# The x tile's transposes moved from slot 6 to slot 7, behind a value unit, and cut into pairs over 64 rows

### What is the reference?

```python
# B=8, Nq=512, Nkv=1024, D=256, 16 heads of 64
def _L0_xattn_ref(x, context, mask, Wq, Wkv, Wout, b_out):
    q = x @ Wq.T
    kv = context @ Wkv.T
    k, v = jnp.split(kv, 2, axis=-1)
    ...
    sim = jnp.einsum('bhid,bhjd->bhij', q, k) * SCALE
    sim = jnp.where(mask[:, None, None, :], sim, max_neg)
    attn = jax.nn.softmax(sim, axis=-1)
    out = jnp.einsum('bhij,bhjd->bhid', attn, v)
    out = out.transpose(0, 2, 1, 3).reshape(B, Nq, HEADS * DIM_HEAD)
    return out @ Wout.T + b_out
...
x = x + _L0_xattn_ref(_layernorm(x, axis=-1), ctx_1024, mask, Wq, Wkv, Wout, b_out)
x = x + _L0_ffn_ref(_layernorm(x, axis=-1), ...)
```

### Which lines change?

The x tile's unit moves from slot 6 to slot 7. In slot 7 the value unit has just written columns 0 to 255 of both banks of `m_ps`; the x tile is now transposed into columns 256 to 383 of both. The two 128x128 transposes become four, each of 64 rows: rows 0 to 63 of `x_n` go into bank 0, rows 64 to 127 into bank 1. ScalarE's copy to `x_t` moves from slot 7 to slot 8, where it stands ahead of the copy of the value unit, and puts the four blocks in order through its access patterns. `taken_before` of slot 8 waits for both copies.

```diff
-X_UNIT = 6
+X_UNIT = 7
...
+        def x_cols(c):
+
+            return slice(KEYS + c * DH, KEYS + (c + 1) * DH)
+
+        def turn_tile(pe):
+
+            for c in range(DC):
+                for r in range(HALVES):
+                    rows_of = slice(r * DH, (r + 1) * DH)
+                    last = pe.transpose(m_ps[:, r, x_cols(c)], x_n[rows_of, c * P:(c + 1) * P], ident[rows_of, rows_of])
+            return last
+
+        def turned_tile():
+
+            return m_ps[:, :, KEYS:KEYS + DC * DH].rearrange("p r (c q) -> p r c q", c=DC)
...
                     if s == X_UNIT and valid(at, 1):
                         wait_step(pe, x_normed, at, 1, 2)
-                        for c in range(DC):
-                            last = pe.transpose(m_ps[:, 1, c * P:(c + 1) * P], x_n[:, c * P:(c + 1) * P], ident[:])
-                        last.then_inc(unit["x"], 1)
+                        turn_tile(pe).then_inc(unit["x"], 1)
...
                     if s == X_UNIT + 1 and valid(at, 1):
                         wait_step(act, unit["x"], at, 1, 2)
                         wait_step(act, tile_stored, at, 16 * 3, 16 * 3)
-                        act.activation(x_t[:], m_ps[:, 1, 0:D], ACT.Copy).then_inc(done["x"], 1)
+                        act.activation(x_t[:].rearrange("p (c r q) -> p r c q", c=DC, r=HALVES), turned_tile(), ACT.Copy).then_inc(done["x"], 1)
```

### What did one profiled run look like?

The page is one execution under the profiler, slowest core; times in us unless marked ns, Lnnn a source line. Parts: engine busy times, 40 slices in busy tenths (PEclk is TensorE's granted clock), DMA queues, the critical chain, the costliest instruction groups (busy, mean ns, idle before and its releaser), DMA issues.

```text
span 1938.7 us, 58789 instructions
## 1 busy us (share of the span) xinstructions
PE 1870.5 (96%) x23772; PEld 1411.9 (73%) x23772; DVE 1390.1 (72%) x2885; ACT 1410.5 (73%) x2496; POOL 1516.5 (78%) x1401
## 2 busy tenths in 40 slices
PE   2899999999999999999999999999999999988998
PEld 2677777777777777777777777777777777756997
DVE  4567777777776776777777777677677777667886
ACT  2677877777777877787777777787778777756775
POOL 1677888778777987788877877798778887767886
PEclk7999999999999999999999999999999999999999
DMA  5532433234333433243323333343324333200110
GB/s 153 137 73 66 121 86 96 76 84 96 98 96 99 108 80 95 69 121 86 95 77 83 97 92 102 99 108 81 93 70 121 86 93 79 68 33 33 56 45 33
DMA packets 151592, 168.85 MB, mean 87 GB/s; under 512 B 77814, under 2 KB 100598, under 8 KB 151068
## 3 DMA queue, kind: packets, MB, share of 16 engines
q1 hardware_dynamic: 151276, 164.97, 32.9%
q0 software_dynamic: 48, 0.13, 0.1%
HBM read 63.33 MB, written 17.83 MB: 42 GB/s over the span
## 4 chain that ended last, share of the span: by engine, by line
PE 93%; DVE 2%; ACT 1%; issue 1%; POOL 1%; DMA 0%; SPq 0%; DVEq 0%; POOLq 0%; ACTq 0%
PE m_ps L794 28%; PE m_ps L864 24%; PE s_ps L848 14%; PE t_ps L832 14%; PE s_ps L849 5%; PE s_ps L943 3%; PE t_ps L973 1%; PE t_ps L974 1%; PE m_ps L955 1%; PE s_ps L937 1%; DVE x_n L1183 1%; PE m_ps L923 1%; DVE s_ps L1152 1%; PE t_ps L964 0%; ACT probs L1055 0%
## 5 line engine op out<-in xcount | busy, mean ns | idle before, releaser
L755 POOL TENSOR_SCALAR probs<-probs,rinv 128x1024 f32<-128x1024 f32 x512 | 597.5, 1167 | 303.8 <-DVE rinv L1159 299.5
L1152 DVE CUSTOM_DVE_ANT_0 s_ps<-s_ps,mask_bias 128x1024 f32<-128x1024 f32 x512 | 630.1, 1231 | 143.2 <-PE s_ps L849 129.7
L1055 ACT ACTIVATE probs<-s_ps,low 128x1024 f32<-128x1024 f32 x512 | 568.1, 1110 | 1.6 <-DVE low L1152 1.5
L864 PE MATMUL m_ps<-pt,v_sb 128*64 128x512 f32 x2048 | 470.9, 602 | 0.0
L848 PE MATMUL s_ps<-k_hi,q_both 64*128 64x512 f32 x1024 | 443.1, 433 | 4.6 <-POOL k_lo L760 2.8
L849 PE MATMUL s_ps<-k_hi,q_both 64*128 64x512 f32 x1024 | 443.3, 433 | 0.0
L1121 DVE COPY pt<-t_ps 128x512 f32<-128x512 f32 x512 | 350.0, 684 | 107.7 <-PE t_ps L832 98.3
L832 PEld LDWEIGHTS t_ps<-ident,probs 64*128 64x128 f32 x8192 | 311.6, 139 | 114.1 <-issue 108.7
L832 PE MATMUL t_ps<-ident,probs 64*128 64x64 f32 x8192 | 344.0, 224 | 8.4 <-DVE pt L1121 6.2
L1026 ACT ACTIVATE pt<-t_ps 128x512 f32<-128x512 f32 x512 | 306.3, 598 | 59.5 <-PE m_ps L864 44.1
L864 PEld LDWEIGHTS m_ps<-pt,v_sb 128*64 128x64 f32 x2048 | 136.4, 137 | 262.1 <-issue 261.6
(11 more groups left out here) (141 smaller groups left out, 3824.0 us busy)
## 6 DMA issues: line engine op xcount, KB each, us to landing
q_both<-q_both SPq DMA_DIRECT2D x128, 256.0 KB, 3.8
wq_both<-wq_both SPq DMA_DIRECT2D x64, 256.0 KB, 5.0
wk_both<-wk_both SPq DMA_DIRECT2D x128, 128.0 KB, 3.2
wv_both<-wv_both SPq DMA_DIRECT2D x64, 256.0 KB, 4.2
raw_w<-in_wq SPq DMA_DIRECT2D x32, 256.0 KB, 5.0
raw_w<-in_wk SPq DMA_DIRECT2D x32, 256.0 KB, 4.2
raw_in<-in_ctxT SPq DMA_DIRECT2D x32, 256.0 KB, 4.6
raw_w<-in_wv SPq DMA_DIRECT2D x32, 256.0 KB, 3.6
```

Of the source, the lines that this page charges most:

```text
L755: pool.tensor_scalar(tile, tile, rinv[:, t:t + 1], 1.0, ALU.mult, ALU.mult).then_inc(normed, 1)
L864: last = pe.matmul(out, now[:, g, 2 * j + r], chunk, start=j == 0, stop=j == QT - 1)
L1055: act.activation(probs[:, t % (2 * QT)], s_ps[:, t % 2], ACT.Exp, bias=low[:, t:t + 1], scale=-1.0, accum_out=rowsum[:, t:t + 1]).then_inc ...
L1152: dve.tensor_tensor_reduce(out=tile, in0=tile, in1=bias, scale=1.0, scalar=LARGEST, op0=ALU.add, op1=ALU.min, accum_out=low[:, s:s + 1]).t ...
```

### What were the times without the change?

| | before |
|---|---|
| time, median of 3 | 1941.85 us (1939.63 to 1942.98) |
| the profiled execution: its time, its span | 1940.51 us, 1938.7 us |
| TensorE busy, its granted clock | 1870.5 us (96%), 0.991 |
| ScalarE, VectorE, GpSimd busy | 1410.5, 1390.1, 1516.5 us |
| chain that ended last | TensorE 93%, VectorE 2%, ScalarE 1%, GpSimd 1% |
| L832, 64-row transposes of probabilities | 344.0 us busy for 8192 |
| L923, the x tile's transposes | 64, in 32 places |

### Did it help?

Run time stayed within half a per cent, down by 0.48%.

The kernel after takes 1931.76 us, median of 5 runs (1931.09 to 1934.47), against 1941.85 us before: 10.1 us less, ratio 0.9952 with a 95% interval of 0.9937 to 0.9966. The profiled execution has a span of 1929.2 us against 1938.7 us. TensorE is busy 1864.2 us (97%) and still holds 93% of the chain of waits. ScalarE, VectorE and GpSimd are busy 1409.7, 1394.0 and 1514.9 us, within 4 us of before, and none of them holds more than 2% of the chain.

What follows compares the result with a forecast made beforehand. TensorE's own stream was taken as the bound. Cheaper transposes (6.4 to 8 us) and seven vanished waits (4.1 us) gave 10.5 to 12 us off, likeliest 1930.9 us, range 1927 to 1939.

Steps and rivals of the forecast that it cites:

- TensorE's order is the path: TensorE, busy 96% of the span with 93% of the chain: work taken from its order shortens the time unless another engine falls behind.
- Four 64-row transposes behind a projection unit: Two full-height transposes in slot 6 cost 0.37 us; four small ones nearer 0.12 us; 6.4 to 8 us saved over 32 steps.
- Seven waits for x_n vanish: TensorE's seven later waits for x_n, 4.1 us together, should go, as x_n is wanted a whole value product later.
- The long wait at the start stays: TensorE's 15.2 us wait for x_n at the start remains, since the next unit waits for other data there too.
- end just in time for the q unit: Slot 8: with the x_t copy (0.38 us) ahead, the value copy ends near 972.2, the q unit would start near 972.3.
- The feared case: ScalarE's copies come later, q unit stalls 0.4 to 0.5 us every step: 15 us lost, about 1946 us; chance of slower 0.05.
- ScalarE did make up for it: ScalarE's idle 0.49 us ahead of the value copy pays back the rest of the added x_t copy's time.
- the upper end of 12: Top of the predicted total gain of 10.5 to 12 us, from cheaper transposes and vanished x_n waits together.

### Why was the prediction right?

The main cause: the x tile's transposes stand on TensorE's path, and they cost 0.37 us a step as two of full height between scores and value product, and cost 0.12 us as four of 64 rows behind a unit of the same row halves. The second cause is that seven waits of TensorE for `x_n`, VectorE's normalised tile of x, 4.1 us in all, no longer arise. The time went from 1941.85 to 1931.76 us, 10.1 us; the forecast was 1930.9 us.

**TensorE's order is the path, so what leaves it comes off the time.** Right. With the four small transposes done twice the kernel took 1935.7 us, 3.9 us more, which is about 31 times the 0.12 us that they take in its timeline (3.7 us).

**Four 64-row transposes behind a projection unit, in place of two of full height, save 0.20 to 0.25 us a step.** Right: a plain step went from 52.37 to 52.15 us, 0.22 us, or 6.8 us over 31 steps. The forecast took 0.37 us and 0.12 us as lumps. What the first is made of was open, and the run with the full-height transposes done twice tells: two more cost 0.22 us, so 0.22 us of the 0.37 us was work and 0.15 us a price paid once for going over to a third shape of tile. With the full-height transposes moved to slot 7, between two stretches of 64-row work, the price is higher still: 0.39 us more than with the four small ones in its timeline, and 1942.5 us, no faster than before the change (ratio 1.0007, 0.9997 to 1.0016). There the new place removed the seven waits, 4.6 us, and the old form took as much back. Of the 0.39 us only 0.10 us is work saved (0.22 against 0.12 us). The other 0.3 us or so goes with the shape of tile, which the four small ones share with their neighbours. The Trainium skill (TensorEngine Tiling (Array Packing), Key Properties) says that changing the tiling mode, and not just the tile, drains TensorE. These traces agree with it, with 0.15 us for the one added change in slot 6.

**Seven waits for x_n vanish.** Right, and a little was gained with them: a step with a wait took 0.65 us more than a plain one, so the seven were worth 4.6 us where the forecast had 4.1 us. VectorE's instruction that makes `x_n` takes 0.74 us in most steps and 1.84 us in every fourth, before and after alike (at 1067.67 before, at 1062.69 after). In slot 6 that held TensorE 0.6 us each time and made a step of 53.02 us. One slot later the value product, 3.65 us, stands between, and no step with the slow instruction shows a wait for `x_n`. What makes it slow was not tested, but the traces point at GpSimd. The first of its 32 executions took 0.41 us. Each of the other 31, before and after alike, ended 0.15 us behind the end of a GpSimd instruction, and in the slow steps it was one instruction later in GpSimd's order. A slow step and a plain one, before (DVE is VectorE and POOL is GpSimd; ends at 1069.51 behind 1069.36, and at 1016.04 behind 1015.89):

```profile
1067.67 1.84 DVE L1183 TENSOR_SCALAR x_n<-x_row,x_mv,x_rstd 128x256 f32<-128x256 f32 x1
...
1068.71 0.65 POOL L711 TENSOR_SCALAR wk_both<-raw_w 128x512 fp32r<-128x512 f32 x1
...
1015.15 0.74 POOL L777 TENSOR_TENSOR x_y<-x_row,bout 128x256 f32<-128x256 f32 x1
...
1015.30 0.74 DVE L1183 TENSOR_SCALAR x_n<-x_row,x_mv,x_rstd 128x256 f32<-128x256 f32 x1
```

**The long wait at the start stays.** Right: 15.2 us before, 16.3 us after.

**ScalarE's copies of the x tile and of the value unit end just in time for the q unit.** Right in its outcome, and partly by luck. The forecast had the value copy end about 0.1 us ahead of the q unit's first matmuls, and it ends 0.18 us ahead of them. But what waits first is the load of their weights. It starts 0.07 us behind the copy's end and is held up 0.17 us in every step, where before it wasn't held up at all. That this costs the matmuls no more than 0.02 us a step (from the transposes of probabilities of slot 8 to the next ones it takes 2.69 us against 2.67 us) was not worked out in the forecast. Nothing was left over: with a second copy of the x tile ahead of the others, 0.28 us more on ScalarE, a step grew by 0.28 us and the kernel took 1940.13 us, 8.4 us more. The feared case, a stall of 0.4 to 0.5 us in each step, would by this have needed the copies to end only as much later (an estimate). ScalarE did make up for it before its next copy of a unit, as forecast: its idle time there fell from 0.49 to 0.25 us.

**Why 10.1 us and not the upper end of 12.** From TensorE's transposes of probabilities at the first slot 8 behind the prologue (79.44 us before, 80.36 us after) to a like place in the last step (1740.82 and 1731.33 us), the kernel after gains 0.92 + 9.49 = 10.4 us. The steps give 6.8 us, the waits with what follows them 7 x 0.65 = 4.6 us, less some one-time waits in single steps, such as 0.44 us for `pt` (the probabilities, transposed) at 650.42. At 79 us it was 0.92 us behind, although at the first transposes of x, at 41 us, it had been 0.56 us ahead. The difference between goes with TensorE's clock in the prologue. Busy time by stretch, with the granted clock in the third column from the right, before and then after:

```profile
52.00:56.00 4.00, 1.88 (x26) 1.53 (x24) 1.69 (x3) 1.65 (x3) 2.33 (x2) 0.91 0.90 215
56.00:60.00 4.00, 1.68 (x19) 1.67 (x20) 0.68 (x1) 0.80 (x2) 1.26 (x1) 0.94 0.74 217
```

```profile
52.00:56.00 4.00, 2.93 (x24) 2.66 (x24) 0.39 (x1) 0.67 (x2) 2.32 (x2) 0.50 1.01 244
56.00:60.00 4.00, 1.75 (x10) 1.58 (x12) 0.06 (x1) 0.73 (x2) 1.26 (x1) 0.50 0.43 146
```

Before, TensorE had 2.4 GHz for most of these 8 us and after it had 1.2 GHz (0.50) throughout. From VectorE's first `x_n` to the first transposes of probabilities it took 32.21 us before and 33.57 us after. The change is not shown to be the reason: with the full-height transposes done twice in the old place these stretches had 0.50 too, and with the four small transposes and a second copy of the x tile on ScalarE they had 0.94 and 0.91, and the same way took 32.45 us. It is worth about 1 us in a profile, and whether it differs on average between the two kernels stays open.

### What carries over to other kernels?

On an engine that is the whole path, price a small piece of work by the gap between its neighbours with and without it, not by its own duration: here 0.15 of 0.37 us went with the change of tile shape. Put small transposes beside work of the same row split and cut them to it; a new place alone, with the old shape, gained nothing. Before a copy is added to an engine off the path, compare its end with the first thing that waits for it. Here that is the load of weights and not the matmul: between copy and matmul there seemed to be 0.18 us, yet the load was already held up, nothing was left, and 0.28 us more of such work took back 8.4 of 10.1 us.

### What did the runs show of the hardware?

Four transposes of 64 rows and 64 moving columns, two row halves in two banks, take 0.12 us of TensorE from start to start at the full clock. Two of 128 rows and 128 columns, which move the same tile, take 0.22 us. A stretch of another tile shape added 0.15 us between scores and value product. Between two stretches of 64-row work it added more: 0.51 us in all for the two full-height transposes (0.12 us for the pairs and 0.39 us more), of which 0.22 us is work, so about 0.3 us for going over and back. A load of weights that waited for ScalarE's copy started 0.07 us behind the copy's end. VectorE's instruction that makes `x_n`, 128x256 numbers, took 0.41 us once and 0.73 to 1.85 us else; in 31 of its 32 executions it ended 0.15 us behind the end of a GpSimd instruction, with the reason not tested.
